# Down weights copied to bf16 ahead of time, more scatter buffers, and the plan moved into the first block

**Trace summary.** The page is one execution under the profiler, slowest core; times in us unless marked ns, Lnnn a source line. Parts: engine busy times, 40 slices in busy tenths (PEclk is TensorE's granted clock), DMA queues, the critical chain, the costliest instruction groups (busy, mean ns, idle before and its releaser), DMA issues. The chain is left out here.

```text
span 1863.6 us, 33009 instructions; the slowest of 8 cores (1838.0 to 1863.6 us)
## 1 busy us (share of the span) xinstructions
PE 1493.5 (80%) x10402; PEld 844.6 (45%) x10402; DVE 692.2 (37%) x1928; ACT 802.4 (43%) x1096; POOL 407.0 (22%) x461
## 2 busy tenths in 40 slices
PE   3877887878888889898986057999999998788770
PEld 2333233322233212222222046899999996566550
DVE  3466566644444433333126523332333221000164
ACT  0144665676667678888970022111111112222223
POOL 1000011210110111111200333111002105777650
PEclk8889698988999978999986557999999999999995
DMA  8411011210110142001000453589997989785567
GB/s 147 68 23 23 2 36 39 58 30 18 29 30 12 40 69 52 30 18 63 13 1 29 91 135 102 99 147 150 158 157 120 157 135 236 144 150 109 129 187 248
DMA packets 88531, 162.29 MB, mean 87 GB/s; under 512 B 13177, under 2 KB 57993, under 8 KB 87984
## 3 DMA queue, kind: packets, MB, share of 16 engines
q0 software_dynamic: 38032, 108.08, 32.8%
q1 hardware_dynamic: 50336, 52.11, 9.2%
HBM read 206.35 MB, written 40.21 MB: 132 GB/s over the span
## 5 line engine op out<-in xcount | busy, mean ns | idle before, releaser
L645 ACT ACTIVATE PT<-pS 128x1024 bf16<-128x1024 f32 (+3 forms) x640 | 540.2, 904 | 230.9 <-PE pS L571 193.7
L1120 PE MATMUL pGU<-W,XT 128*128 x4524 | 552.0, 277 | 51.6 <-issue 47.7
L1120 PEld LDWEIGHTS pGU<-W,XT 128*128 128x128 bf16 x4524 | 435.0, 99 | 142.4 <-issue 88.9
L590 PE MATMUL pAV<-PT,Vs 128*128 128x512 bf16 (+3 forms) x1280 | 382.5, 379 | 81.6 <-DVEq L723 48.7
L571 PE MATMUL pS<-QZ,KT 64*128 64x512 bf16 (+3 forms) x1280 | 246.6, 379 | 31.1 <-ACT PT L645 28.6
L1200 ACT ACTIVATE sG<-pGU 128x512 bf16<-128x512 f32 x110 | 64.5, 587 | 340.8 <-PE pGU L1120 340.8
L571 PEld LDWEIGHTS pS<-QZ,KT 64*128 64x128 bf16 x1280 | 68.0, 94 | 290.5 <-issue 286.8
L590 PEld LDWEIGHTS pAV<-PT,Vs 128*128 128x128 bf16 x1280 | 85.5, 100 | 230.1 <-issue 209.7
L1235 DVE TENSOR_TENSOR hN<-sG,pGU 128x512 bf16<-128x512 bf16 x110 | 74.1, 673 | 277.6 <-ACT sG L1200 277.4
L1063 POOL DMA_INDIRECT ybuf<-ys,dest x156 | 155.1, 994 | 80.8 <-ACT ys L1215 44.0
L1215 ACT ACTIVATE ys<-pGU,wslot 128x256 bf16<-128x256 f32 x156 | 70.1, 474 | 198.8 <-PE pGU L1120 156.6
(11 more groups left out here) (182 smaller groups left out, 1261.5 us busy)
## 6 DMA issues: line engine op xcount, KB each, us to landing
W<-w_gu POOLq DMA_DIRECT2D x88, 512.0 KB, 16.4
W<-w_dn POOLq DMA_DIRECT2D x32, 512.0 KB
xtt<-xt POOLq DMA_DIRECT2D x16, 512.0 KB, 5.2
xqt<-xq SPq DMA_DIRECT2D x16, 512.0 KB, 4.3
out_q<-og SPq DMA_DIRECT2D x16, 512.0 KB, 3.3
hsp<-hT SPq DMA_DIRECT2D x63, 128.0 KB, 9.8
XT<-hsp SPq DMA_DIRECT2D x9, 896.0 KB, 30.1
xfd<-xsc SPq DMA_DIRECT2D x16, 256.0 KB, 2.1
```

The lines of the kernel that those rows point to most:

```text
L590: te.matmul(pAV[i][:, q:512], Vf[:, c:c + 128], PT[n % NPT][:, i, q:512], start=(kc == 0), stop=(kc == 8 * g + 7)).then_inc(av, 1)
L645: s.activation(PT[n % NPT][:, :, q:512], pS[n % 2][:, :, q:512], AF.Exp, bias=0.0, scale=SCALE).then_inc(expd, 1)
L1120: return te.add_instruction(mybir.InstMatmult(name=nc.get_next_instruction_name(), start_tensor_calc=first, stop_tensor_calc=final, tile_s ...
```

**Starting point.**

| what | before |
|---|---|
| median of 3 runs | 1866.28 us |
| lowest, highest | 1863.73, 1952.07 us |
| the profiled execution's own time | 1865.17 us |
| its span (the slowest core; the cores lie between 1838.0 and 1863.6) | 1863.6 us |
| TensorE busy | 1493.5 us (80%) |
| GpSimd busy | 407.0 us (22%) |
| ScalarE busy | 802.4 us (43%) |
| VectorE busy | 692.2 us (37%) |
| software DMA queue (GpSimd's) | 108.08 MB, 32.8% of 16 engines |
| hardware DMA queue | 52.11 MB, 9.2% of 16 engines |

**Task.**

```
x = layernorm(x + attention(x))          # softmax(L_q . J L_k * 6**-0.5) v, then W_o
scores = softmax(x @ w_router)           # 8 experts, the best two, weights made to sum to 1
h = silu(x @ w_gate[e]) * (x @ w_up[e])  # 1024 -> 1408, for the rows that chose e
y = sum over the two e of weight[e] * (h @ w_down[e])
out = layernorm(x + y)
```

**Change tried.** A DRAM tensor `wdb` takes a bf16 copy of the down weights. In the first block GpSimd issues 32 copies from DRAM to DRAM, at steps from 40 on that lie at least 9 apart and have no bias addition and no row split of GpSimd in the next 8 steps; the loads of the first gate and up chunk keep to the same kind of steps. SyncE's queue then loads the down weights from `wdb`: the first column chunk at the last gate and up chunk, the others paced by finished down blocks. The scatter buffers become 15 instead of 8. The second gate and up chunk is loaded one expert after every fourth gather, not ahead of all gathers. The plan and the zeroing of the gather buffers move to the end of the first block; there the late rows are also normalised earlier. In the first block VectorE's work on a key and query tile is cut in two at different steps. At the end, the statistics of the next four tiles are taken before the current ones are written, and ScalarE writes 512 columns of each row instead of 768, VectorE the rest.

```diff
+    wdb_h = nc.dram_tensor("wdb", [NCOL, 128, NE, NHC * 256], BF16).ap()
+WD_STEP = 40
+QUIET = 8
+def quiet_steps(first, count, gap):
+    steps = []
+    n = first
+    while len(steps) < count:
+        if n >= NSTEP - 8 or not any(AFTER[k][m] for k in ("xb", "hl") for m in range(n, min(n + QUIET, NSTEP))):
+            steps.append(min(n, NSTEP - 1))
+            n += gap
+        else:
+            n += 1
+    return steps
+W0_AT = quiet_steps(W0_STEP, NE, 4)
+WD_AT = quiet_steps(WD_STEP, NCOL * NE, 9)
...
             for n in range(NSTEP):
...
+                for i in [i for i in range(NCOL * NE) if WD_AT[i] == n]:
+                    g.dma_start(out=wdb_h[i // NE][:, i % NE, :], in_=wd_h[i // NE][:, i % NE, :]).then_inc(wdb_in, 16)
+            g.wait_ge(av, 2 * NSTEP)
+            for b in plan.xg:
+                g.memset(b[:], 0.0)
...
+            te.wait_ge(ranked, NSLOT)
+            te.matmul(pS[0][:, 0, 0:8], cst[:, 128:256], maccb[:], start=True, stop=True).then_inc(count, 1)
...
-                if kind == "xh":
+                if kind == "wo" and k and t > LATE:
+                    norm_rows(t - 1)
+                    split_late(t - 1)
+                if kind == "xh" and t == NSLOT - 1:
                     norm_rows(t)
                     split_late(t)
                 take_side(x)
+            v.wait_ge(count, 1)
+            v.tensor_copy(plan.n_t[:], pS[0][:, 0, 0:8])
...
-    NY = 8
-    ys = [at("ys%d" % i, [128, 256], BF16, A_SG + 512 * i) for i in range(NY)]
+    NY = 15
+    ys = [at("ys%d" % i, [128, 256], BF16, A_SG + 512 * i if i < 8 else A_HT + 512 * (i - 7)) for i in range(11)]
+    ys += [XT[:, 8 + i // 2, 7, 256 * (i % 2):256 * (i % 2) + 256] for i in range(NY - 11)]
...
-            load_gu(1)
-            g.wait_ge(planned, 1)
-            g.wait_ge(zeroed, 1)
             for i in range(NI):
...
+                if i % 4 == 3 and i // 4 < NE:
+                    g.dma_start(out=WB[1][:, i // 4, :], in_=wgu_h[1][:, i // 4, :]).then_inc(w_in[1], 16)
...
             for q in range(NCOL):
                 for i in range(NI):
                     m = q * NI + i
-                    if q < NCOL - 1 and i % 4 == 0 and i < 32:
-                        if i == 0 and q:
-                            g.wait_ge(y_mm, NI * q)
-                        load_down(q + 1, i // 4)
                     g.wait_ge(y_sb, m + 1)
...
         @blk.sync
...
+            sy.wait_ge(wdb_in, 16 * NCOL * NE)
+            for e in range(NE):
+                sy.dma_start(out=WE[:, e, :], in_=wdb_h[0][:, e, 2048:2816]).then_inc(wd_in[0], 16)
+            sy.wait_ge(gu, LASTC)
+            for e in range(NE):
+                load_down(0, e)
             for j in range(NQUAD):
...
+            for q in range(1, NCOL):
+                for e in range(NE):
+                    if q > 1:
+                        sy.wait_ge(y_mm, NI * (q - 1) + 3 * e)
+                    elif e:
+                        sy.wait_ge(y_mm, 3 * e)
+                    load_down(q, e)
...
+            inverse_stds(0)
+            for b in range(4):
+                s.wait_ge(neg, b + 1)
                 for t in range(4 * b, 4 * b + 4):
-                    s.activation(og[:, t, 0:768], R[:, t, :], AF.Identity, bias=lnv[:, t:t + 1],
+                    if t == 4 * b + 2 and b < 3:
+                        inverse_stds(b + 1)
+                    s.activation(og[:, t, 0:512], R[:, t, 0:512], AF.Identity, bias=lnv[:, t:t + 1],
                                  scale=rst[:, t:t + 1]).then_inc(out_s, 1)
```

More of the change, by code:

```diff
@@ L55, in quad_items, with __init__ @@
     return min(4, NI - 4 * j)
+class Plan:
+    def __init__(self, at):
+        o = A_HR
+        self.n_t = at("n_t", [128, NE], F32, o)
+        self.cmpk = at("cmpk", [128, NE, 16], F32, o + 64)
+        self.blk_t = at("blk_t", [128, NE], F32, o + 640)
+        self.cumt = at("cumt", [128, NE, NE], F32, o + 704)
+        self.cum = at("cum", [128, NE], F32, o + 960)
+        self.le = at("le", [128, NI, NE], F32, o + 1024)
+        self.lc = at("lc", [128, NI, NE], F32, o + 2304)
+        self.ei = at("ei", [128, NI], F32, o + 3584)
+        self.ce = at("ce", [128, NI], F32, o + 3744)
+        self.rk = at("rk", [128, NI], F32, o + 3904)
+        self.ni = at("ni", [128, NI], F32, o + 4064)
+        self.inv = at("inv", [128, NI], F32, o + 4224)
+        self.xrow = at("xrow", [128, NI], F32, o + 4384)
+        self.idx = at("idx", [128, NI], U32, o + 4544)
+        self.e7 = at("e7", [128, NI], F32, o + 4704)
+        self.adr = at("adr", [128, NI, 12], F32, o + 4864)
+        self.metas = at("metas", [128, NI, 4], F32, o + 6752)
+        self.hi = at("hi", [128, NI], F32, o + 7392)
+        self.t39 = at("t39", [128, NI], F32, o + 7552)
+        self.xg = [at("xg%d" % i, [128, XROW], BF16, A_W1 + 49152 + 2080 * i) for i in range(4)]
+        self.tab = at("tab", [128, NI, 12], I32, A_TAB)
 def build_program():
@@ L92, in build_program @@
         maccb = at("maccb", [128, NE], BF16, A_EB + 1664)
+        wdb_in = sem("wdb_in")
         w0_in = (at("W0", [128, NE, 2048], BF16, A_W0), sem("w0"))
+        plan = Plan(at)
         with ExitStack() as st:
             phase_ab(nc, st, sem, at, xt_h, xq_h, kvalid_h, ident_h, tri_h, qsign_h, wkq_h, wv_h, bv_h, wo_h, bob_h, wr_h,
-                     ctab_h, xdisp_h, xfd_h, wgu_h, ident, ctab, cst, maccb, epsb, w0_in)
+                     ctab_h, xdisp_h, xfd_h, wgu_h, wd_h, wdb_h, wdb_in, ident, ctab, cst, maccb, epsb, w0_in, plan)
         with ExitStack() as st:
-            phase_d(nc, st, sem, at, wgu_h, wd_h, out_h, xdisp_h, xfd_h, hsp_h, ybuf_h,
-                    ident, ctab, cst, maccb, epsb, w0_in)
+            phase_d(nc, st, sem, at, wgu_h, wdb_h, wdb_in, out_h, xdisp_h, xfd_h, hsp_h, ybuf_h,
+                    ident, ctab, cst, maccb, epsb, w0_in, plan)
     return nc
@@ L158, in side_table @@
             lo, hi = lo + 6, hi - 24
+        pos = [lo + (hi - lo) * i // len(seq) for i in range(len(seq))]
+        starts = [step_no(g, p, 0) + LAG for p in range(8) if lo <= step_no(g, p, 0) + LAG < hi]
+        fixed = {}
         for i, x in enumerate(seq):
-            at_step[lo + (hi - lo) * i // len(seq)].append(x)
+            if x[0] == "kq" and starts:
+                b = min(starts, key=lambda s: abs(s - pos[i]))
+                if b not in fixed.values() and all(b > fixed[m] for m in fixed):
+                    fixed[i] = b
+        for b in starts:
+            if b not in fixed.values():
+                i = min((i for i in range(len(seq)) if i not in fixed), key=lambda m: abs(pos[m] - b))
+                if all((b > fixed[m]) == (i > m) for m in fixed):
+                    fixed[i] = b
+        for i, b in fixed.items():
+            pos = [min(s, b) if m < i else max(s, b) if m > i else b for m, s in enumerate(pos)]
+        for s, x in zip(pos, seq):
+            at_step[s].append(x)
     final = []
@@ L190, in after_table @@
                "hl": [[] for _ in range(NSTEP)], "xb": [[] for _ in range(NSTEP)],
-               "re": [[] for _ in range(NSTEP)], "rp": [[] for _ in range(NSTEP)], "xq": [[] for _ in range(NSTEP)],
+               "re": [[] for _ in range(NSTEP)], "rp": [[] for _ in range(NSTEP)], "xq": [[] for _ in range(NSTEP)], "ex": [[] for _ in range(NSTEP)],
                "send": [[] for _ in range(NSTEP)]}
@@ L218 @@
 AFTER = after_table()
+def quiet_steps(first, count, gap):
[10 more added lines that the diff above has]
+WD_AT = quiet_steps(WD_STEP, NCOL * NE, 9)
 PAIR_END = {last_step(i) + LAG + 1: i for i in range(31)}
 def phase_ab(nc, st, sem, at, xt_h, xq_h, kvalid_h, ident_h, tri_h, qsign_h, wkq_h, wv_h, bv_h, wo_h, bob_h, wr_h,
-             ctab_h, xdisp_h, xfd_h, wgu_h, ident, ctab, cst, maccb, epsb, w0_in):
+             ctab_h, xdisp_h, xfd_h, wgu_h, wd_h, wdb_h, wdb_in, ident, ctab, cst, maccb, epsb, w0_in, plan):
     sb = lambda *a: st.enter_context(nc.sbuf_tensor(*a))
@@ L404, in _ @@
                     nxt += 1
[L405 to L410, removed]
                 for t in AFTER["xb"][n]:
@@ L416, in _ @@
                     send_rows(t)
+                for e in [i for i in range(NE) if W0_AT[i] == n]:
+                    if e == 0:
+                        g.wait_ge(freed, SIDE_NO["turn", 15, 0] + 1)
+                        g.wait_ge(side, SIDE_NO["v", 15, 3] + 1)
+                    g.dma_start(out=w0_in[0][:, e, :], in_=wgu_h[0][:, e, :]).then_inc(w0_in[1], 16)
+                for i in [i for i in range(NCOL * NE) if WD_AT[i] == n]:
[3 more added lines that the diff above has]
+                g.memset(b[:], 0.0)
             for t in range(LATE, NSLOT):
@@ L887, in _ @@
                     v.drain().then_inc(masked, 1)
+                for j in AFTER["ex"][n]:
+                    exterior_rest(j)
                 for j in AFTER["lk"][n]:
@@ L915, in _ @@
                 take_side(x)
-def phase_d(nc, st, sem, at, wgu_h, wd_h, out_h, xdisp_h, xfd_h, hsp_h, ybuf_h,
```

(81 more changed lines are left out.)

70 lines of the change are left out of this document (8 added, 62 removed).

**Outcome.** The kernel now needs 2.9% less time.

| what | before | after |
|---|---|---|
| median | 1868.07 us (4 runs) | 1812.03 us (4 runs, 1804.29 to 1817.57) |
| ratio of the runs, 95% interval | 1 | 0.9705 [0.9656, 0.9753] |
| span of the slowest core in the profile | 1863.6 us (core 3) | 1809.8 us (core 7) |
| spans of all cores | 1838.0 to 1863.6 us | 1772.3 to 1809.8 us |

The kernel is 56 us faster. Each ratio is to the kernel before as measured beside that run: its median there was 1866.1 us for the place alone and for the second chunk's loads, and 1876.48 us for the other four experiments.

A forecast was written before the change was run, and what follows sets the result against it. The prediction took eight scatter buffers and GpSimd's queue, not TensorE, to bound the down stage. It summed 1866 - 42 - 14 - 5 - 6 + 6 to about 1805 us, range 1770 to 1838.

The forecast's parts named there:

- the largest term of the sum: Down stage: freed GpSimd queue, halved load bytes and fifteen scatter buffers save about 42 us.
- The down stage: About 1550 to 1806 us: 156 blocks at 1.38 us instead of 1.65, about 42 us less.
- its two windows: Two 20 us windows of the down stage before, with 138 and 121 matmuls: 1.59 and 1.82 us a block.
- The first gather: Between the blocks: landing takes 18.4 us behind eight weight loads; spread loads leave about 4, so 14 us less.
- Memsets and plan: Between the blocks: overlapped with the last scatters, they give some 5 us more.
- The end: Last loads and ScalarE's 3.78 us row groups follow one another; shorter rows and early statistics give 6 us.
- The copies: Under attention: 32 copies on the queue of the x tiles; TensorE has slack, 6 us charged.
- The rival of 1901 us: Copies delay x tiles and scatters 60 us, down stays, 25 us saved elsewhere; no chance of its own given.

The follow-up runs named there:

- the place alone: Kernel before, with only the side work placed as after the change (12 key and query tiles, 18 other pieces): 1825.69 us, 0.9795.
- the second chunk's loads: Kernel after, with the eight loads of the second gate and up chunk issued ahead of all gathers again: 1824.36 and 1833.53 us in the two runs that count.
- the other four experiments: Kernel after with place and cut undone (1851.36 us), place undone (1835.18), cut undone (1808.12), or 8 address registers a down block instead of 11 (1807.12).

**Why the number was right and the reasons mostly wrong.**

The forecast was 1805 us and the measurement 1812.03, but the largest term of the sum came out at nothing, and the largest gain was not in the sum. Two errors of about 40 us cancelled, so the number is right by luck.

**The main cause, which the prediction left out.** While TensorE runs attention, side work is done between its steps, among it the tiles of keys and queries, each of which takes VectorE 6 us. The change moves pieces of this side work, 30 of 193 and among them all 12 such tiles of the loop, to the fourth step of a head pair, right behind VectorE's copy of the finished sums of the pair before. Spread evenly, some of them fell ahead of this copy or of the last masks of a pair, and TensorE waited: its idle time before the weighted sums was 81.6 us and is 43.3. Attention ended 38.7 us earlier. Part of the waiting only moved to other matmuls: TensorE's whole idle time in attention fell from 128.6 to 114.9 us. The larger part of the gain is its busy time, 790.8 to 767.6 us for the same matmuls, as the granted clock rose from 0.899 to 0.923; about 3 us are an earlier start.

With this move alone in the kernel before, the time was 1825.69 us beside 1866.1, ratio 0.9795 [0.9776, 0.9814]. The change also cuts VectorE's work on a tile in two pieces at different steps. In the kernel after, the time was 1851.36 us with the move and the cut undone, 1835.18 with the move alone undone and 1808.12 with the cut alone undone (the kernel before took 1876.48 beside these): the move is the cause, and the cut adds nothing to it, though it recovers part of the gain where the move is missing. Shown is the move of all 30 pieces; how much of it the tiles make, and whether the shorter waits are what raised the clock, no run shows.

The prediction cited only the 7.3 us that TensorE lost before the projections of the values, as slack against copies. It did not look at the largest idle row of the same list, 81.6 us before the weighted sums. The description of the change ahead of the prediction names the cut of VectorE's work but not the move.

**The down stage: 42 us forecast, 2.4 measured.** The step that failed is the reading that eight buffers waiting for their scatters set the pace, so that fifteen buffers and freed queues would bring a block from 1.65 to 1.38 us. The observations were right (GpSimd half idle, DMA at a third), but they only said who did not set the pace. The slower of its two windows (1.82 us a block) lies on core 3, one of four cores whose evictions by ScalarE came late; core 7, one of the other four, took 1.58 in the median. TensorE loads the addresses of a block's 11 weight tiles from a table into registers, 1.33 us for each block, before and after the change, and the first matmul of a block starts 0.06 us after its load has ended, in the median of the blocks. With 8 registers loaded for a block instead of 11, the load took 0.59 us and a block 1.20 us on cores 0 to 3, whose down stage fell from 251 to 187 us. On the other four, where ScalarE evicted late, it fell only from 261 to 253 us, and the kernel's time, 1807.12 us, is theirs; why ScalarE was late is open. The Trainium skill's page "DMA: Bandwidth & Descriptors", section "Latency and other measured facts", gives a floor of about 600 ns for a tensor load: the load of 8 registers agrees (592 ns), and that 11 take more than twice as long is seen only in this trace. The load was there to be read in the trace of before, among the readers of the address table; "issue" before a matmul, with no engine to blame, was the hint.

**The first gather: 14 us forecast, 12.0 measured.** The forecast was that the gather lands late because eight weight loads stand ahead of it on its queue. That is right, and for the reason given. From issue to first use it went from 15.6 to 3.6 us as the median of the cores, and with the eight weight loads of the second chunk issued ahead of all gathers again, it took 22.8.

**Memsets and plan: 5 us forecast, 11.5 measured.** They were to overlap with the last scatters of rows. The mechanism is as forecast, the size was too small: the passage from the last scatter to the first gather went from 17.1 to 5.6 us. In the chain of before, memsets and plan alone ran from 1054 to 1066 us, so 12 us could have been read off. No run took this part alone, so its share of the passage is argued.

**The end: 6 us less forecast, 4.3 us more measured.** Shorter rows of ScalarE and statistics taken ahead were to give this. ScalarE's rows did become shorter (1.01 to 0.80 us), but VectorE took the other 256 columns beside its statistics and became the engine that the last stores wait for. Only the engine that was relieved had been costed, not the one that took the work. This too is read from the traces, not from a run.

**The copies: 6 us more forecast.** With the side work placed and VectorE's work done as before, and all 32 copies of the weights in place, attention ended 1.7 us later than before, from a start 3.2 us earlier: at most some 5 us. The rival of 1901 us, in which the copies hold back x tiles and scatters by 60 us, had nothing in it.

**What to carry to other kernels.**

When one engine seems slack, look for what the critical engine itself does between its instructions: a wait put down to "issue" at a steady pace that doesn't change with DMA load points at its own sequencer, here at a register load that can be listed like any tile. Long side work on an in-order engine costs nothing or some microseconds a time (TensorE's longest such wait was 4.7 us), depending on whether something urgent is queued behind it; place it where the steps need nothing of that engine. Read the busy time beside the idle time: here more of the gain stood in TensorE's busy time, at a higher granted clock, than in its waits. And a forecast that comes out right should still be checked stage by stage: here two stages were each wrong by 40 us or more.

**What the runs showed that was not expected.**

- A load of 8 registers takes TensorE's sequencer 0.59 us, one of 11 takes 1.33 us (medians 592 and 1326 to 1342 ns in all stretches shown). Three registers more cost 0.74 us.
- With the side work moved, TensorE did the same matmuls of attention in 23 to 24 us less busy time, as the granted clock was 0.923 to 0.930 instead of 0.899. Time at the lower of its two levels fell from 185.9 to 135.8 us after the change and to 123.2 us with the move alone (medians of the cores).
- In the down stage the cores of one die evict late. After the change ScalarE starts 0.15 us after a block's last matmul on cores 0 to 3, and on none of them over 1 us for any of 156 blocks; on cores 4 to 7 the medians are 0.62 to 0.84 us, and 59 to 76 blocks of each core wait over 1 us (worked out from the records). It wasn't always the same die: in the run with the second chunk's loads ahead of the gathers it was cores 0 to 3, and in the profile of before cores 0 to 3 had 41 to 60 such blocks and the others 1 to 9. In the run that loads 8 registers a block this sets the kernel's time, 1807 us where the other die is done by 1741. On core 7 of that run TensorE's increments of the semaphore that ScalarE waits for are recorded in bursts, some of them 4 to 5 us after the matmul. Why is open.
